# Statistics of the first batch in halves, the flux network's bias and weights on other engines, and 14 steps of identity products on TensorE

## The edit

It changes six things. The statistics of the first batch (P0) come in two halves of four tiles, each with its own variance sum and its own power on GpSimd. The set-up of ScalarE, VectorE and TensorE is cut into single steps (CT, WK, RP, CM, WQ, SB) that stand apart in the lists; GpSimd makes the identity first, and `tri`, `trile` and `ones` in a later step KC. The wait for the small bias loads moves from ScalarE's set-up to its first GE, and `wmod` comes in two transfers. The bias of the flux network moves from a GpSimd pass to four Silu calls of ScalarE with a bias column each, and its weights from a GpSimd pass and a VectorE sum to four VectorE operations. Fourteen steps WU of four identity products each write `q_A`, which nothing reads before the quantizer starts. The ORDER lists of all four engines are written anew; their beginnings are shown.

```diff
 # ORDER, beginnings
 "gpsimd":
-    P0:0 P0:1 P0:2 GO:0 GC:0 GB:0 GE:0 V0:0 V1:0 V2:0 P0:3 V3:0 GF:0 GO:1 GC:1 GB:1 W2:0 GE:1 V0:1
+    P0:0 KC:0 P0:1 P0:2 P0:3 GC:0 GB:0 V0:0 GF:0 V1:0 GO:0 V2:0 V3:0 GC:1 GB:1 W2:0 V0:1
 "scalar":
-    setup:0 KW:0 PX:0 PX:1 PX:2 PP:0 PP:1 PX:3 PP:2 PX:4 PP:3 PX:5 MB:0 PX:6 XN:8 PP:4 PP:5 GA:0 XN:9 PX:7
+    CT:0 WK:0 CM:0 PX:0 KW:0 PX:1 PX:2 PP:0 WQ:0 PP:1 PX:3 PX:4 PP:2 PX:5 PP:3 PX:6 XN:8 MB:0 PX:7 XN:9 PP:4
+    GA:0 PP:5 PX:8 XN:10
 "vector":
-    P0:0 MV:0 XN:0 XN:1 XN:2 XN:3 P0:1 PP:0 XN:4 XN:5 PP:1 P0:2 PP:2 XN:6 GA:0 P0:3 PP:3 W0:0 GB:0 XN:7 GK:0
+    P0:0 XN:0 XN:1 MV:0 XN:2 SB:0 P0:1 XN:3 PP:0 XN:4 XN:5 P0:2 PP:1 XN:6 XN:7 P0:3 PP:2 GA:0 PP:3 W0:0 GB:0
+    PP:4 GK:0
 "tensor":
-    setup:0 KW:0 PX:0 PX:1 PX:2 PP:0 PP:1 PX:3 PP:2 PX:4 PP:3 PX:5 MB:0 PX:6 PP:4 PP:5 PX:7 PP:6 PX:8 GC:0
+    WU:0 WU:1 CT:0 WU:2 RP:0 WK:0 CM:0 PX:0 KW:0 PX:1 WU:3 PX:2 PP:0 WQ:0 PP:1 PX:3 WU:4 PX:4 PP:2 PX:5 PP:3
+    PX:6 MB:0 PX:7 PP:4 WU:5 WU:6 PP:5 WU:7 WU:8 PX:8 WU:9 PP:6 GC:0 WU:10 PX:9 WU:11 GE:0 PP:7 PP:8 V0:0
+    PP:9 V1:0 PX:10 PX:11 WU:12 PP:10 V2:0 WU:13 V3:0 PP:11
 # statistics
+        def stat_spans(b):
+            return [slice(0, T // 2), slice(T // 2, T)] if b == 0 else [slice(0, T)]
+        def stat_count(b, k):
+            return k + 1 if b == 0 else b + 2
 ...
 # sync
-            sp.dma_start(wmod_sb[:, :], wmod).then_inc(S["wmod"], 16)
+            sp.dma_start(wmod_sb[:, 0:2 * D], wmod[:, 0:2 * D]).then_inc(S["wmod0"], 16)
 ...
             sp.dma_start(x_all[:, 1], x_v[1]).then_inc(S["x1"], 16)
+            sp.dma_start(wmod_sb[:, 2 * D:6 * D], wmod[:, 2 * D:6 * D]).then_inc(S["wmod"], 16)
 # gpsimd
             def P0(b):
-                pool.wait_ge(S["ve"], b + 1)
-                g.tensor_tensor(rstd[:, b, :], ve[:, b, :], mhalf[:, 0:T], ALU.pow).then_inc(S["rstd"], 1)
-                pool.wait_ge(S["rstd"], b + 1)
-                g.tensor_tensor(nmr[:, b, :], nmean[:, b, :], rstd[:, b, :], ALU.mult).then_inc(S["nmr"], 1)
+                for k, w in enumerate(stat_spans(b)):
+                    pool.wait_ge(S["ve"], stat_count(b, k))
+                    g.tensor_tensor(rstd[:, b, w], ve[:, b, w], mhalf[:, w], ALU.pow).then_inc(S["rstd"], 1)
+                if b >= XN_VECTOR:
...
+                    g.tensor_tensor(nmr[:, b, :], nmean[:, b, :], rstd[:, b, :], ALU.mult).then_inc(S["nmr"], 1)
             def GB(b):
 ...
-                pool.wait_ge(S["hin0"], b + 1)
-                h4 = hin[:, :, :, :].rearrange("p t h j -> p (t h) j")
-                g.tensor_tensor(h4, h4, btf1_b[:, :].unsqueeze(1).to_broadcast([P, T * H, HM]), ALU.add)\
-                    .then_inc(S["hin"], 1)
-            def GE(b):
-                pool.wait_ge(S["hmid"], b + 1)
-                h4 = hmid[:, :, :, :].rearrange("p t h j -> p (t h) j")
-                g.tensor_tensor(h4, h4, wtf2_b[:, :].unsqueeze(1).to_broadcast([P, T * H, HM]), ALU.mult)\
-                    .then_inc(S["hz0"], 1)
 # scalar
-            def setup(_):
-                t = bank(("CT", 0))
-                a.activation(scT[:, :], t[:, 0:NB], ACT.Silu).then_inc(S["a_free"], 1)
-                for k, dst in enumerate((wqT, wkT)):
-                    t = bank(("WT%d" % k, 0))
-                    a.activation(dst[:, :], t[:, 0:P], ACT.Copy).then_inc(S["a_free"], 1)
-                act.wait_ge(S["wsm"], 16 * 5)
-                a.activation(btf2_h[:, :], btf2_b[:, :], ACT.Copy, scale=0.5).then_inc(S["btf2h"], 1)
+            def CM(_):
+                t = bank(("CM", 0))
+                a.activation(colmod[:, 0, :], t[:, 0:NB], ACT.Copy).then_inc(S["col"], 1)
+                a.activation(colmod[:, 1, :], t[:, NB:2 * NB], ACT.Identity, bias=1.0).then_inc(S["a_free"], 1)
 ...
             def GS(b):
-                a.activation(hmid[:, :, :, :], hin[:, :, :, :], ACT.Silu).then_inc(S["hmid"], 1)
+                for j in range(HM):
+                    a.activation(hmid[:, :, :, j], hin[:, :, :, j], ACT.Silu, bias=btf1_b[:, j:j + 1]).then_inc(S["hmid"], 1)
             def GE(b):
 ...
+                    act.wait_ge(S["wsm"], 16 * 5)
+                    a.activation(btf2_h[:, :], btf2_b[:, :], ACT.Copy, scale=0.5).then_inc(S["btf2h"], 1)
 # vector
             def P0(b):
-                for t in range(T):
 ...
+                for k, w in enumerate(stat_spans(b)):
+                    dve.wait_ge(S["x0b" if k else "x%d" % b], 16)
+                    for t in range(w.start, w.stop):
+                        v.bn_stats(st6[:, r, t, :], x_all[:, b, t, :]).then_inc(S["bn"], 1)
+                    for t in range(w.start, w.stop):
+                        dve.wait_ge(S["bn"], T * b + t + 1)
+                        v.bn_aggr(mv[:, r, t, 0:2], st6[:, r, t, :]).then_inc(S["mv"], 1)
 ...
+                    v.tensor_reduce(ve[:, r, w], mv[:, r, w, 1:3], axis=AX.X, op=ALU.add).then_inc(S["ve"], 1)
+                    v.tensor_scalar(nmean[:, r, w], mv[:, r, w, 0], -1.0, None, ALU.mult).then_inc(S["nmean"], 1)
             def GE(b):
 ...
-                v.tensor_reduce(hz[:, :, :].rearrange("p t h -> p (t h)"), h4, axis=AX.X, op=ALU.add)\
-                    .then_inc(S["hz"], 1)
+                v.tensor_scalar(hz[:, :, :], hmid[:, :, :, 0], wtf2_b[:, 0:1], None, ALU.mult).then_inc(S["hz"], 1)
+                for j in range(1, HM):
+                    dve.wait_ge(S["hz"], HM * b + j)
+                    v.scalar_tensor_tensor(hz[:, :, :], hmid[:, :, :, j], wtf2_b[:, j:j + 1], hz[:, :, :],
+                                           ALU.mult, ALU.add).then_inc(S["hz"], 1)
 # tensor
+            def WU(n):
+                pe.wait_ge(S["ident"], 1)
+                for k in range(4):
+                    last = te.matmul(q_A[:, 0:P], ident[:, :], ident[:, :], start=True, stop=True)
+                last.then_inc(S["warm"], 1)
```

More of the change, by code:

```diff
@@ L59 @@
     "gpsimd": """
[L60 to L64, removed]
@@ new lines @@
+        GF:1 O3:0 O3:1 L1:0 GC:2 QR:4 L1:1 GB:2 O3:2 W3:0 QO:4 QR:5 GO:2 O3:3 V0:2 V1:2 L1:2 QO:5 V2:2 V3:2 QR:6
+        O3:4 GF:2 GH:0 L1:3 QO:6 O3:5 GB:3 L1:4 QR:7 GC:3 QR:8 QO:7 O3:6 L1:5 V0:3 QO:8 V1:3 L1:6 V2:3 QR:9 V3:3
+        QR:10 QO:9 O3:7 O3:8 GF:3 L1:7 QO:10 QR:11 O3:9 L1:8 QO:11 QR:12 GO:3 O3:10 L1:9 QO:12 L1:10 O3:11 QR:13
+        GH:1 QR:14 QO:13 O3:12 L1:11 GH:2 QO:14 QR:15 O3:13 O3:14 L1:12 QO:15 L1:13 QR:16 QR:17 QO:16 O3:15 GH:3
+        QO:17 L1:14 L1:15 QR:18 QR:19 QO:18 QO:19 QR:20 QR:21 QO:20 QO:21""",
@@ new lines @@
+    "scalar": """
+        CT:0 WK:0 CM:0 PX:0 KW:0 PX:1 PX:2 PP:0 WQ:0 PP:1 PX:3 PX:4 PP:2 PX:5 PP:3 PX:6 XN:8 MB:0 PX:7 XN:9 PP:4
+        GA:0 PP:5 PX:8 XN:10 PP:6 GD:0 GS:0 PX:9 PP:7 XN:11 W1:0 PP:8 GE:0 PP:9 PX:10 GA:1 PX:11 PP:10 PP:11
+        GG:0 XN:12 GD:1 GS:1 PX:12 O2:0 XN:13 XN:14 O2:1 PP:12 GE:1 GA:2 PX:13 L1:0 O2:2 XN:15 PP:13 O2:3 PX:14
+        L1:1 GG:1 QA:4 GD:2 W3:0 GS:2 PX:15 N4:0 L1:2 PP:14 QA:5 PP:15 F1:0 GE:2 O2:4 GA:3 QA:6 O2:5 L1:3 N4:1
+        F1:1 N4:2 L1:4 F3:0 F1:2 QA:7 GS:3 GG:2 O2:6 GD:3 QA:8 L1:5 F4:0 O2:7 N4:3 F1:3 L1:6 O2:8 N4:4 F3:1 F1:4
+        QA:9 F3:2 QA:10 F4:1 N4:5 L1:7 F1:5 O2:9 N4:6 GE:3 L1:8 QA:11 F1:6 F3:3 O2:10 F4:2 GG:3 N4:7 F3:4 QA:12
+        L1:9 O2:11 F4:3 L1:10 F1:7 N4:8 O2:12 F1:8 QA:13 L1:11 F3:5 F4:4 F3:6 QA:14 N4:9 O2:13 F1:9 F4:5 O2:14
+        L1:12 N4:10 QA:15 F4:6 L1:13 F3:7 F1:10 N4:11 F1:11 QA:16 F4:7 F3:8 O2:15 QA:17 L1:14 F4:8 F3:9 N4:12
+        F1:12 N4:13 L1:15 F1:13 F3:10 QA:18 F4:9 F3:11 QA:19 F4:10 F4:11 N4:14 F1:14 N4:15 F1:15 F3:12 QA:20
+        F3:13 F4:12 QA:21 F4:13 F3:14 F4:14 F3:15 F4:15""",
@@ new lines @@
+    "vector": """
+        P0:0 XN:0 XN:1 MV:0 XN:2 SB:0 P0:1 XN:3 PP:0 XN:4 XN:5 P0:2 PP:1 XN:6 XN:7 P0:3 PP:2 GA:0 PP:3 W0:0 GB:0
+        PP:4 GK:0 W1:0 PP:5 GE:0 PP:6 GF:0 GA:1 PP:7 W2:0 PP:8 GB:1 PP:9 GG:0 GY:0 GK:1 GA:2 PP:10 O1:0 O1:1
+        GF:1 GE:1 O1:2 PP:11 O3:0 GB:2 O3:1 GY:1 L1:0 PP:12 GG:1 L1:1 O1:3 GK:2 Q:4 O3:2 O3:3 QT:4 PP:13 Q:5
+        O1:4 L1:2 GF:2 GE:2 O1:5 PP:14 QT:5 PP:15 F1:0 GA:3 Q:6 GB:3 O3:4 L1:3 GK:3 O1:6 QT:6 O3:5 F1:1 L1:4
+        GY:2 GG:2 Q:7 L1:5 F1:2 Q:8 QT:7 O1:7 O3:6 GE:3 QT:8 O1:8 L1:6 O3:7 GF:3 F1:3 Q:9 F1:4 Q:10 QT:9 O1:9
+        O3:8 L1:7 QT:10 F1:5 Q:11 L1:8 O1:10 GG:3 O3:9 GY:3 QT:11 F1:6 Q:12 L1:9 O1:11 O3:10 O1:12 QT:12 L1:10
+        O3:11 F1:7 Q:13 L1:11 F1:8 Q:14 QT:13 O1:13 O3:12 QT:14 O1:14 L1:12 F1:9 Q:15 O3:13 O3:14 L1:13 QT:15
+        O1:15 F1:10 Q:16 L1:14 F1:11 Q:17 QT:16 O3:15 QT:17 L1:15 F1:12 Q:18 F1:13 Q:19 QT:18 QT:19 F1:14 Q:20
+        F1:15 Q:21 QT:20 QT:21""",
@@ L125, in adaln_block_kernel @@
     XN_VECTOR = 2
+    N_WARM = 14
     KRING = 3
@@ L248, in adaln_block_kernel @@
         steps = {engine: order(engine) for engine in ORDER}
-        fills_a = {"setup": ["CT", "WT0", "WT1"], "KW": ["KW"], "MB": ["MB%d" % b for b in range(NB)],
+        fills_a = {"CT": ["CT"], "WK": ["WT1"], "CM": ["CM"], "WQ": ["WT0"], "KW": ["KW"], "MB": ["MB%d" % b for b in range(NB)],
```

(107 more changed lines are left out.)

96 lines of the change are left out of this document (39 added, 57 removed).

## The computation

```python
mod = (silu(c) @ wmod).reshape(B, 6, 1, -1)
sa, ca, ga, sb, cb, gb = (mod[:, k] for k in range(6))
ga, gb = (sign(g) * maximum(abs(g), 0.25) for g in (ga, gb))
h = layernorm(x) * (1 + ca) + sa
x = x + ga * attn(h)
h = layernorm(x) * (1 + cb) + sb
x = x + gb * ffn(h)

def attn(x):
    q, k, v = l2norm(heads(x @ Wq)), l2norm(heads(x @ Wk)), heads(x @ Wv)
    beta = sigmoid(x @ Wb)
    fast, slow = sigmoid(x @ Wfd + bfd), sigmoid(x @ Wsd + bsd)
    k_beta, v_scaled = k * beta, v * beta
    flux = clip(sigmoid(silu(k_beta @ Wtf1 + btf1) @ Wtf2 + btf2), 0.01, 0.99)
    fast_w, slow_w = (exp(cs[-1] - cs) for cs in (cumsum(log(fast + 1e-6)), cumsum(log(slow + 1e-6))))
    M_fast, M_slow = (einsum('ld,le->de', k_beta * w, v_scaled) / (w.sum() + 1e-6) for w in (fast_w, slow_w))
    alpha = 0.5 + 0.3 * flux
    return (alpha * (q @ M_fast) + (1 - alpha) * (q @ M_slow)) @ Wo

def ffn(x):        # quant: blockwise FP4 and back
    h = silu(quant(x) @ quant(w_gate).T) * (quant(x) @ quant(w_up).T)
    return quant(h) @ quant(w_down).T
```

## The kernel as it stood

| what | value |
|---|---|
| time, median of 3 runs | 222.32 us (221.98 to 222.64) |
| time of the profiled execution | 222.68 us |
| span of the profiled execution | 220.9 us |
| TensorE (PE) busy | 185.0 us, 84% |
| VectorE (DVE) busy | 178.0 us, 81% |
| GpSimd (POOL) busy | 155.8 us, 71% |
| ScalarE (ACT) busy | 143.8 us, 65% |

### Its profile

One profiled execution on the slowest core, in us unless ns is written; L12 is line 12 of the kernel. 1 busy time (PEld: TensorE's weight loads), 2 busy tenths in 40 slices (PEclk: granted clock), 3 DMA queues, 4 the chain that ended last, 5 costly groups with the idle time before them and its releaser, 6 DMA issues. The chain is left out here.

```text
span 220.9 us, 3435 instructions
## 1 busy us (share of the span) xinstructions
PE 185.0 (84%) x924; PEld 131.6 (60%) x924; DVE 178.0 (81%) x432; ACT 143.8 (65%) x328; POOL 155.8 (71%) x183
## 2 busy tenths in 40 slices
PE   0789939798999979498897989799799898978983
PEld 0434405363767647365764967577779495764873
DVE  3647998888598959999999998988998887876730
ACT  2057898999999797954594365466356477364541
POOL 7330306697998999599897998778669868774540
PEclk9999996999999999999999999999999999999999
DMA  6690000000000000000000000000000000001011
GB/s 184 167 253 2 0 0 1 0 3 0 1 0 1 0 4 0 0 0 0 4 24 0 0 27 25 1 24 4 0 24 24 24 27 24 3 25 49 0 47 50
DMA packets 11355, 5.66 MB, mean 26 GB/s; under 512 B 1668, under 2 KB 11208, under 8 KB 11336
## 3 DMA queue, kind: packets, MB, share of 16 engines
q1 hardware_dynamic: 11024, 5.31, 8.6%
q10 hardware_dynamic: 312, 0.13, 0.2%
HBM read 3.34 MB, written 2.10 MB: 25 GB/s over the span
## 5 line engine op out<-in xcount | busy, mean ns | idle before, releaser
L458 POOL TENSOR_TENSOR q_r<-q_x,q_rs 128x960 f32<-128x960 f32 (+2 forms) x18 | 29.8, 1653 | 14.8 <-DVE q_rs L927 14.6
L1048 PE MATMUL pa<-wcat,hT 128*128 128x496 f32 x64 | 33.1, 650 | 3.2 <-ACT sq L581 2.0
L470 POOL TENSOR_TENSOR q_o<-q_r,q_sp 128x960 f32<-128x960 f32 (+2 forms) x18 | 29.6, 1645 | 8.1 <-DVE q_r L938 7.5
L1118 PE MATMUL pa<-guT,hqT 128*128 128x352 f32 x64 | 25.4, 478 | 4.0 <-ACT hqT L665 3.7
L1141 PE MATMUL pa<-wdg,fqT 128*128 128x128 f32 x192 | 26.7, 275 | 0.0
L1120 PE MATMUL pv<-guT,hqT 128*128 128x352 f32 x64 | 24.5, 464 | 0.0
L1141 PEld LDWEIGHTS pa<-wdg,fqT 128*128 128x128 f32 x192 | 24.0, 192 | 0.0
L674 ACT ACTIVATE sgl<-pa 128x352 f32<-128x352 f32 x32 | 14.3, 462 | 13.1 <-PE pa L1118 9.4
L659 ACT ACTIVATE q_A<-q_r 128x960 f32<-128x960 bf16 (+2 forms) x18 | 15.9, 884 | 9.8 <-POOL q_r L458 6.6
L1048 PEld LDWEIGHTS pa<-wcat,hT 128*128 128x128 f32 x64 | 12.2, 208 | 15.6 <-issue 6.4
L935 DVE SCALAR_TENSOR_TENSOR q_x<-q_A,q_r 128x960 f32<-128x960 f32 (+2 forms) x18 | 18.5, 1030 | 3.4 <-ACT q_A L659 3.3
(11 more groups left out here) (150 smaller groups left out, 454.0 us busy)
## 6 DMA issues: line engine op xcount, KB each, us to landing
out_dram<-x_all SPq DMA_DIRECT2D x16, 128.0 KB, 1.8
x_all<-in_L_attn_x_dram SPq DMA_DIRECT2D x3, 512.0 KB, 5.6
x_all<-in_L_attn_x_dram SPq DMA_DIRECT2D x2, 256.0 KB, 3.3
wmod_sb<-in_L_wmod_dram SPq DMA_DIRECT2D x1, 384.0 KB, 4.9
wraw<-in_L_ffn_w_down_dram SPq DMA_DIRECT2D x1, 176.0 KB, 4.3
wraw<-in_L_ffn_w_gate_dram SPq DMA_DIRECT2D x1, 128.0 KB, 3.7
wraw<-in_L_ffn_w_up_dram SPq DMA_DIRECT2D x1, 128.0 KB, 3.3
wcat<-in_L_attn_Wq_dram ACTq DMA_DIRECT2D x1, 64.0 KB, 2.6
```

Of the source, the lines that this page charges most:

```text
L458: g.tensor_tensor(blocks(q_r[:, s % 2, c]), blocks(q_x[:, s % 2, c]), spread(q_rs[:, s % 2, n]), ALU.mult)\
L470: g.tensor_tensor(blocks(q_o[:, s % 2, c]), blocks(q_r[:, s % 2, c]), spread(q_sp[:, s % 2, n]), ALU.mult)\
L1048: te.matmul(bank_a(("PP%d" % k, i))[:, 0:NCAT], hT[:, b, 2 * j + k, :], wcat[:, :], start=True, stop=True).then_inc(S["a_full"], 1)
L1118: te.matmul(bank_a(("G%d" % k, i))[:, 0:I], lhs, guT[:, 0, :], start=True, stop=True)\
```

## Forecast, written ahead of the run

The front was taken as a chain, with a full ScalarE queue behind it. Terms -3 -2 +2 -1.5 +0.5, about -4, plus 1.5 us for the later pair, gave -5.5: 216.8 us, range 212.5 to 220.5.

## Measured

Change in run time: -1.2%.

The changed kernel takes 219.49 us (218.90 to 220.86) against 222.33 us; the ratio is 0.9881, with a 95% interval of 0.9857 to 0.9904, so 2.1 to 3.2 us less. The profiled execution has a span of 217.4 us against 220.9. Forecast were 5.5 us less.

What follows compares the result with a forecast made beforehand.

Steps and rivals of the forecast that it cites:

- The start: Front: ScalarE's 4.4 us wait at a small bias load goes away; first projection at about 9.2 us, 3 us earlier.
- the charge of 0.5: TensorE's front: identity products that hold up real ones were charged 0.5 us.
- TensorE's rate: First eight projection records: identity products bring the faster rate early, saving about 2.4 us, of which 2 were credited.
- That the lead passes through: From 42 to 60 us ScalarE is busy 17.84 of 18 us, so an earlier front should reach the end.
- 1.5 us credited for the pair normalized ahead of the modulation work: Later pair, normalised before the modulation work, where TensorE's weight load waited 4.52 us: 1.5 us less.
- 1.5 us credited for GpSimd's shorter list: GpSimd loses two passes a batch, about 8 us; only the first value pass surely starts earlier: 1.5 us less.
- 2 us charged to ScalarE and VectorE: Flux network over four batches: 1 us for ScalarE's bias by column, as much for VectorE's weighted sums.

## Looking back

### Why the forecast had the direction right and the size wrong

The forecast was 5.5 us less; measured were 2.6 us less (222.33 us times 1 - 0.9881). It had two parts: 4.5 us for an earlier first projection and a faster TensorE (3 and 2, less 0.5 for identity products in the way of real ones), and 1 us for all the rest of the change. The first part came out in its sum, though not by the way that was forecast; the second did not.

The main causes of the gain are the earlier start and the identity products. With the old wait for the bias loads put back and the identity products left out, and the rest of the change kept, the kernel took 1.0114 of the time before, against 0.9881 with them: 2.33%, 5.2 us. And the main cause of the shortfall is that the rest of the change costs 2.5 us (1.6 to 3.4) where a gain of 1 was forecast.

Point by point:

- The start. Forecast were a first projection at 9.2 us and 3 us; it came at 9.91 against 12.24 us, 2.33 us earlier. Without the identity products it came at 9.37 us: one step of them, 1.06 us on TensorE, stands ahead of the third pair's transposes, and the 0.54 us are about the charge of 0.5 that was made for them. With the wait for the bias loads put back alone the kernel lost 2.1 us (0.9975 against 0.9881).
- TensorE's rate. Forecast were 2 us, from eight projection records that take 6.23 us before; they take 3.73 us after, and without the products the kernel lost 1.8 us. The size came out, but by luck: the records were not what made it. Without the products four of them were slow and the fourth tile came 0.7 us later, yet VectorE still stood 1.39 us at the transfer of the third batch ahead of the eighth tile, so that nothing of it came through; the eighth tile was 0.6 us later only as that transfer landed 0.57 us later. The step that failed is that ScalarE's passes, which follow each tile, would hand the saving on. What the products gave lies at 32 to 36 us, 1.4 us in the trace, which the forecast had not priced: without them TensorE had idled for 4.62 us, and the granted clock there was 0.57 in the mean, against 1.00 with them. The Trainium skill says in "TensorE: Matmul & The Clock Gate", Part 1, that the clock has two levels, 2.4 and 1.2 GHz, and that the lower one is the default, which activity lifts and idleness brings back. This stretch agrees.
- That the lead passes through. The forecast said that a full ScalarE hands an earlier front on to the end. From the eighth tile on this held: with start and products both undone, the last output tile was evicted 4.9 us later (219.76 against 214.81), as the eighth tile was 4.2 us later, and with two VectorE steps put ahead of the third batch's statistics both came 0.8 to 0.9 us earlier. Shifts changed on the way where the granted clock fell: with the bias wait put back the lag was 2.2 us up to 105 us and 3.0 us behind a stretch from 110 to 118 us at 0.57 in the mean. Ahead of the eighth tile the lead did not pass through.
- The step that failed first: 1.5 us credited for the pair normalized ahead of the modulation work, since TensorE's weight load waited 4.52 us for it. That wait was not on the path. ScalarE, which empties every projection in its own order, was busy 11.09 of the 12 us from 24 to 36 us. The same move alone, in the kernel before, was 0.4% slower (1.0038; 1.0015 to 1.0061). TensorE had transposed that pair by 29.0 us, and ScalarE scaled it at 34.57 us, with the same lead of 0.9 to 1.0 us that this execution had ahead of the moved step; TensorE merely waited 4.27 us for ScalarE in its place.
- The second failed step: 1.5 us credited for GpSimd's shorter list, against 2 us charged to ScalarE and VectorE. The bias is a swap: ScalarE's Silu grew from 0.63 to 1.76 us a batch, and with the pass put back on GpSimd ScalarE waited 1.05 us for it; that kernel took 0.9897 (0.9857 to 0.9937), the same. The first value pass, whose earlier start was the reason for the credit, came 2.7 us later with the weights back on GpSimd, and ScalarE's steps of the first three batches were not later for it. With the weights on GpSimd again the place of the last batch's pass in its order decides: behind other work that waits itself the kernel took 1.0017, in a gap 0.9821 (0.9777 to 0.9866), against 0.9881. So the move of the weights was a loss against the better place, and by the traces one that arises at a single point: at 110 us of the changed kernel a VectorE operation on two values per partition takes 1.54 us beside a GpSimd pass, and 0.19 us with the weights back. The charge in busy time was too small as well: four Silu calls cost 7.1 us over the kernel in place of 2.5, and VectorE's four operations 7.8 in place of 2.7, where 1 us each was charged. But ahead of 108 us this busy time moved later steps by less than 0.2 us.
- What the forecast did not have at all: VectorE takes the statistics of the third batch ahead of ready work and stands 1.38 us at their transfer. It landed between 16.0 and 16.8 us in the six traces in which VectorE waits for it, and in the five of them with the order of the changed kernel the eighth tile is evicted 3.37 us behind the start of these statistics, whenever the fourth tile came (13.10 to 14.52 us). The front's lead, 4.7 us at the fourth tile, is 2.8 us at the eighth. With two VectorE steps moved ahead of that wait, every later step came 0.8 to 0.9 us earlier in the trace (0.9851; the interval, 0.9817 to 0.9885, does not tell it from 0.9881 alone).

By the ratios the weights cost 1.3 us, and by the trace the order costs 0.9 us; with the bias at nothing that is 2.2 of the 2.5 us. All have intervals of about a microsecond, and the rest stays open.

For ScalarE's four calls the Trainium skill has a price ("ScalarE: Activation LUTs", "What ACT_TABLE_LOAD costs": 280 ns plus 0.833 ns per element with a bias column, and an overlap of 93 ns), by which four of them would take an estimated 1.27 us (4 x 387 - 3 x 93). The trace has 1.76 us, for a source read at every fourth element, and the measurement decides.

### What to carry to other kernels

An engine's idle time is worth only what the engine that ends the path can use: before crediting a wait, look at whether the engine downstream had a gap there, which here the windows already showed (ScalarE busy 11.09 of 12 us). Where the order on each engine is fixed, a shift passes to the end nearly whole as long as the granted clock stays, but a load's landing time in the middle of the front clips what lies ahead of it (the eighth tile 3.37 us behind it in five traces), and ready work belongs ahead of the wait for it. Before a difference of some tenths of a microsecond between two traces is given to an edit, compare when such a load landed in each. Here the filler products paid in an idle stretch in the middle of the kernel, while what they saved ahead of the first real products was hidden behind such a load.

### What the runs showed of the hardware

A VectorE operation on two values per partition took 1.54 us when it started 0.30 us after a GpSimd pass of 1.82 us, and ended with it; 0.13 us ahead of the same pass it took 0.19 us. Between the two kernels with this difference the steps ahead of it were 0.3 us later and the steps behind it 1.5 us earlier. The Trainium skill says in "SBUF — State Buffer" ("SBUF: two separate sides") that VectorE and GpSimd share a pair of ports as an exclusive lock for the whole instruction, and that a VectorE operation with two SBUF inputs takes part, against a GpSimd operation that reads SBUF. This pair of rows agrees.

The granted clock's column stands at 1.00 from the start of the trace of the kernel before, although the same 128-column transposes take 0.42 to 0.47 us up to 12.4 us and 0.27 us from 18.3 us on. In the first microseconds the rate is to be read from the instructions.

The transfer of the third batch was issued at 10.65 or 10.66 us in every trace of the changed kernel and of those made from it, and in the six traces in which VectorE waits for it, the statistics behind it started between 16.00 and 16.83 us. Against the changed kernel this shifted the eighth tile by up to 0.6 us.
